# A graph network's node stage: degrees summed on ScalarE and GpSimd, dinv and the flag behind the residual

## What was changed

VectorE's first operations of the node stage (cast of the last row, sum over the 50 blocks, maximum, flag, `dinv`) leave their place at the head of the stage. ScalarE casts the row; GpSimd adds its 50 blocks pairwise in seven adds; maximum, flag and `dinv` stay on VectorE, behind the residual and ahead of the second layer norm. `beta` is added to `x` in the setup stage, where it was added to the layer norm's result in the node stage. At the head of the propagation the factor HI = 16 is multiplied into `dinv` (125x50) and no longer into `yn` (125x2400).

```diff
--- before.py
+++ after.py
@@ -446,6 +446,9 @@
                     v.tensor_copy(rows[:, :, H:H + 1], mult[:, :].unsqueeze(2))
                     link(v.tensor_tensor(rows[:, :, 0:H], hn[:, :, :], mult[:, :].unsqueeze(2).to_broadcast([TE, LO, H]),
                                          ALU.mult))
+                    v.wait_ge(loaded_weights, 16 * WEIGHTS)
+                    link(v.tensor_tensor(xn[:, :, :], xn[:, :, :], beta_b[0:TE, :].unsqueeze(1)
+                                         .to_broadcast([TE, LO, H]), ALU.add))
                     v.wait_ge(tile_found, 16 * (QG + 1))
                     for c in range(QG + 1):
                         link(v.tensor_scalar(below[:, 0:TE], found[:, c, :], group_node[:, c:c + 1], 0.0, ALU.is_lt,
@@ -518,6 +521,8 @@
             last_row = nodes.enter_context(nc.sbuf_tensor("last_row", [DP, NG // DP, LO, GN], F8))
             last_row_f = nodes.enter_context(nc.sbuf_tensor("last_row_f", [DP, NG // DP, LO, GN], F32))
             degree = nodes.enter_context(nc.sbuf_tensor("degree", [DP, NG // DP, GN], F32))
+            half_sums = nodes.enter_context(nc.sbuf_tensor("half_sums", [DP, NG // DP, LO // 2, GN], F32))
+            row_cast, summed = sem("row_cast"), sem("summed")
             degree_rows = nodes.enter_context(nc.sbuf_tensor("degree_rows", [LO, TE], F32))
             biggest = nodes.enter_context(nc.sbuf_tensor("biggest", [DP, 1], F32))
             ps_degree = nodes.enter_context(nc.psum_tensor("ps_degree", [P, 512], F32))
@@ -540,9 +545,27 @@
 
                 @block.scalar
                 def _(a):
+                    a.wait_ge(row_in, 16)
+                    a.activation(last_row_f[:, :, :, :].rearrange("p g j d -> p (g j d)"),
+                                 last_row[:, :, :, :].rearrange("p g j d -> p (g j d)"), ACT.Copy).then_inc(row_cast, 1)
                     root(a, 2)
                     root(a, 3)
                     root(a, 4)
+
+                @block.gpsimd
+                def _(p):
+                    def add(out, a, b, n):
+                        p.tensor_tensor(out, a, b, ALU.add).then_inc(summed, 1)
+                        p.wait_ge(summed, n)
+                    p.wait_ge(row_cast, 1)
+                    add(half_sums[:, :, :, :], last_row_f[:, :, 0:25, :], last_row_f[:, :, 25:50, :], 1)
+                    add(half_sums[:, :, 0:12, :], half_sums[:, :, 0:12, :], half_sums[:, :, 12:24, :], 2)
+                    add(half_sums[:, :, 0:6, :], half_sums[:, :, 0:6, :], half_sums[:, :, 6:12, :], 3)
+                    add(half_sums[:, :, 0:3, :], half_sums[:, :, 0:3, :], half_sums[:, :, 3:6, :], 4)
+                    add(half_sums[:, :, 0, :], half_sums[:, :, 0, :], half_sums[:, :, 1, :], 5)
+                    add(half_sums[:, :, 2, :], half_sums[:, :, 2, :], half_sums[:, :, 24, :], 6)
+                    p.tensor_tensor(degree[:, :, :], half_sums[:, :, 0, :], half_sums[:, :, 2, :], ALU.add
+                                    ).then_inc(degree_ready, 1)
 
                 @block.tensor
                 def _(t):
@@ -553,24 +576,6 @@
 
                 @block.vector
                 def _(v):
-                    v.wait_ge(row_in, 16)
-                    link(v.tensor_copy(last_row_f[:, :, :, :].rearrange("p g j d -> p (g j d)"),
-                                       last_row[:, :, :, :].rearrange("p g j d -> p (g j d)")))
-                    v.tensor_reduce(degree[:, :, :], last_row_f[:, :, :, :].rearrange("p g j d -> p g d j"), AX.X,
-                                    ALU.add).then_inc(degree_ready, 1)
-                    link(v.tensor_reduce(biggest[:, :], last_row_f[:, :, :, :].rearrange("p g j d -> p (g j d)"), AX.X,
-                                         ALU.max))
-                    link(v.tensor_scalar(flags[0:DP, 4:5], biggest[:, :], float(FINE), None, ALU.is_ge))
-                    v.sem_inc(flags_ready, 1)
-                    v.wait_ge(flag_mm, 1)
-                    link(v.tensor_reduce(flag_f[:, 1:2], ps_flag[0:1, 0:5], AX.X, ALU.add))
-                    link(v.tensor_copy(flag_i[:, 1:2], flag_f[:, 1:2]))
-                    v.wait_ge(degree_mm, 1)
-                    link(v.tensor_scalar(stat[:, 0, :], ps_degree[0:TE, 0:LO], 1.0, None, ALU.add))
-                    v.sem_inc(root_asked, 1)
-                    roots[0] += 1
-                    v.wait_ge(root_done, roots[0])
-                    link(v.reciprocal(dinv[:, :], stat[:, 1, :]))
                     link(v.tensor_scalar(stat[:, 0, :].unsqueeze(2), agg[:, :, H:H + 1], 1e-8, None, ALU.max))
                     link(v.reciprocal(stat[:, 1, :], stat[:, 0, :]))
                     link(v.tensor_tensor(work[:, :, :], agg[:, :, 0:H], bc(stat[:, 1, :]), ALU.mult))
@@ -578,9 +583,21 @@
                     layer_norm(v, hn[:, :, :], work[:, :, :], sq1[:, :, :])
                     link(v.tensor_tensor(work[:, :, :], work[:, :, :], gamma_b[0:TE, :].unsqueeze(1)
                                          .to_broadcast([TE, LO, H]), ALU.mult))
-                    link(v.tensor_tensor(work[:, :, :], work[:, :, :], beta_b[0:TE, :].unsqueeze(1)
-                                         .to_broadcast([TE, LO, H]), ALU.add))
                     link(v.tensor_tensor(xn[:, :, :], xn[:, :, :], work[:, :, :], ALU.add))
+                    v.wait_ge(row_cast, 1)
+                    link(v.tensor_reduce(biggest[:, :], last_row_f[:, :, :, :].rearrange("p g j d -> p (g j d)"), AX.X,
+                                         ALU.max))
+                    link(v.tensor_scalar(flags[0:DP, 4:5], biggest[:, :], float(FINE), None, ALU.is_ge))
+                    v.sem_inc(flags_ready, 1)
+                    v.wait_ge(degree_mm, 1)
+                    link(v.tensor_scalar(stat[:, 0, :], ps_degree[0:TE, 0:LO], 1.0, None, ALU.add))
+                    v.sem_inc(root_asked, 1)
+                    roots[0] += 1
+                    v.wait_ge(root_done, roots[0])
+                    link(v.reciprocal(dinv[:, :], stat[:, 1, :]))
+                    v.wait_ge(flag_mm, 1)
+                    link(v.tensor_reduce(flag_f[:, 1:2], ps_flag[0:1, 0:5], AX.X, ALU.add))
+                    link(v.tensor_copy(flag_i[:, 1:2], flag_f[:, 1:2]))
                     layer_norm(v, xn[:, :, :], hn[:, :, :], sq1[:, :, :])
                     link(v.tensor_scalar(hn[:, :, :], hn[:, :, :], 0.0, None, ALU.max))
 
@@ -1712,6 +1729,7 @@
     kept = dead[:, 0:CG * GB // 4].bitcast(F8).rearrange("p (o g j d) -> p o g j d", o=1, g=CG, j=LO)
     more = dead[0:TE, CG * GB // 4:CG * GB // 4 + LO * H].rearrange("p (j f) -> p j f", j=LO)
     chunk = sb("chunk", [P, RING, CG, LO, GN], F8)
+    high = sb("high", [TE, LO])
     y_parts = sb("y_parts", [TE, 2, LO, 2 * H], F16)
     yn = sb("yn", [TE, LO, H])
     scale = sb("scale", [TE, 2, LO])
@@ -1837,8 +1855,8 @@
         link(v.tensor_tensor(scale[:, 0, :], dinv[:, :], dinv[:, :], ALU.mult))
         link(v.tensor_scalar(scale[:, 0, :], scale[:, 0, :], 1.0 - ALPHA, None, ALU.mult))
         link(v.tensor_scalar(scale[:, 1, :], dinv[:, :], (1.0 - ALPHA) / HI, None, ALU.mult))
-        link(v.tensor_tensor(yn[:, :, :], hn[:, :, :], bc(dinv[:, :]), ALU.mult))
-        link(v.tensor_scalar(yn[:, :, :], yn[:, :, :], HI, None, ALU.mult))
+        link(v.tensor_scalar(high[:, :], dinv[:, :], HI, None, ALU.mult))
+        link(v.tensor_tensor(yn[:, :, :], hn[:, :, :], bc(high[:, :]), ALU.mult))
         for c in range(NC):
             split(0, QT * c, tiles(c))
         link(v.tensor_scalar(more[:, :, :], yn[:, :, :], ALPHA, None, ALU.mult))
```

## The computation

```python
h = relu(layernorm(x))
# layer 1
gate = silu(edge_attr @ W1.T + b1) @ W2.T + b2 + adapt_logit
msg  = gate * h[dst] * (cw * mult[dst])[:, None]
agg  = segment_sum(msg, src) / clip(segment_sum(mult[dst], src), 1e-8)[:, None]
x    = x + layernorm(h + agg) * gamma + beta
# layer 2
h    = relu(layernorm(x))
deg  = 1 + segment_sum(ones, dst)
dinv = rsqrt(deg)
y = h
for _ in range(5):
    y = 0.2 * segment_sum(dinv[row] * dinv[col] * y[row], col) + 0.8 * h
out = x + y
```

## The kernel as it stood

| what | us |
|---|---|
| time, median of 3 runs (lowest to highest) | 3473.17 (3467.19 to 3477.11) |
| the profiled execution's own time | 3461.75 |
| its span in the trace | 3459.8 |
| busy: PE / DVE / ACT / POOL | 2691.0 / 2612.6 / 2114.1 / 1638.7 |
| node stage: first DMA issue of its block to first issue behind the branch | 2662.91 to 2726.76 |
| first and last matmul of the propagation | 2737.13 to 3454 |

### Its profile

The page is one execution under the profiler, slowest core; times in us unless marked ns, Lnnn a source line. Parts: engine busy times, 40 slices in busy tenths (PEclk is TensorE's granted clock), DMA queues, the critical chain, the costliest instruction groups (busy, mean ns, idle before and its releaser), DMA issues. The chain is left out here.

```text
span 3459.8 us, 81889 instructions
## 1 busy us (share of the span) xinstructions
PE 2691.0 (78%) x18617; PEld 1840.4 (53%) x18617; DVE 2612.6 (76%) x9563; ACT 2114.1 (61%) x5087; POOL 1638.7 (47%) x1677
## 2 busy tenths in 40 slices
PE   2418888888888777788888777866665399999999
PEld 1205556555655555566655555545564266666666
DVE  3839999999999999999999999979998711111110
ACT  1008888888888888888888888878886000000000
POOL 0717777777777777777777777750000000000000
PEclk9859999999999999999999999987766699999999
DMA  9964454444444544445544455435553466666765
GB/s 220 402 227 115 116 122 116 123 116 121 117 122 116 123 116 123 117 121 118 120 119 119 120 119 120 117 102 150 150 148 106 177 274 246 276 262 243 279 248 198
DMA packets 429642, 557.67 MB, mean 161 GB/s; under 512 B 202974, under 2 KB 414095, under 8 KB 416524
## 3 DMA queue, kind: packets, MB, share of 16 engines
q1 hardware_dynamic: 306239, 447.04, 43.5%
q10 hardware_dynamic: 69457, 61.43, 5.7%
q0 software_dynamic: 53856, 48.03, 4.5%
HBM read 412.56 MB, written 143.70 MB: 161 GB/s over the span
## 5 line engine op out<-in xcount | busy, mean ns | idle before, releaser
L748 POOL DMA_INDIRECT msg_tab<-msg,target x1600 | 1556.2, 973 | 511.9 <-issue 348.9
L814 PE MATMUL ps_rows<-window,dst_t 128*128 128x168 bf16 x4800 | 465.9, 255 | 294.7 <-DVE msg L1065 294.6
L1792 PE MATMUL ps_prop<-chunk,y_parts 125*96 125x504 fp8e4 (+1 forms) x3000 | 622.4, 367 | 0.0
L918 ACT ACTIVATE gate<-ps_gate,adapt_cw,edge_cols 125x48 f32<-125x48 f32 x1600 | 515.2, 397 | 120.7 <-DVE adapt_cw L1101 111.4
L814 PEld LDWEIGHTS ps_rows<-window,dst_t 128*128 128x128 bf16 x4800 | 386.2, 106 | 349.0 <-DVE msg L1065 346.8
L1089 DVE TENSOR_SCALAR code_hot<-code_iota,code_in 128x400 bf16<-128x400 f16 x1800 | 517.3, 323 | 0.0
L1792 PEld LDWEIGHTS ps_prop<-chunk,y_parts 125*96 125x96 f16 x3000 | 361.2, 123 | 237.2
L1820 DVE TENSOR_TENSOR t<-ps_node,yn 125x192 f32<-125x192 f32 (+1 forms) x65 | 22.8, 350 | 585.9 <-PE ps_node L1770 585.9
L1804 ACT ACTIVATE sums_t<-ps_prop 96x500 f32<-96x500 f32 (+1 forms) x65 | 36.8, 566 | 696.8 <-PE ps_prop L1792 696.8
L1095 DVE SCALAR_TENSOR_TENSOR junk_z<-free_idx,ztype,ps_rows 125x119 bf16<-125x119 f32 x1600 | 460.4, 335 | 0.2 <-DVE ztype L1077 0.2
L844 PE MATMUL ps_count<-code_hot,hi_hot 128*128 128x400 bf16 x1800 | 409.6, 336 | 6.3 <-DVE code_hot L1089 4.5
(11 more groups left out here) (229 smaller groups left out, 4216.2 us busy)
## 6 DMA issues: line engine op xcount, KB each, us to landing
chunk<-counts SPq DMA_DIRECT2D x55, 3150.0 KB, 10.3
dst_keys<-dst_rows SPq DMA_DIRECT2D x200, 250.0 KB
parts_in<-msg_tab SPq DMA_DIRECT2D x400, 125.0 KB, 2.2
hi_keys<-hi_rows SPq DMA_DIRECT2D x200, 244.1 KB
counts<-slab ACTq DMA_DIRECT2D x200, 200.0 KB
msg_tab<-zeros SPq DMA_DIRECT2D x30, 1225.0 KB, 26.0
attr<-in_edge_attr_dram SPq DMA_DIRECT2D x200, 156.2 KB
msg_tab<-msg,target POOLq DMA_INDIRECT x1600
```

The source lines that it names most:

```text
L748: p.indirect_dma_start(msg_tab[i], bass.IndirectOffsetOnAxis(ap=target[:, par, i:i + 1], axis=0), msg[:, par, i, :], None).then_inc(scatte ...
L814: m = t.matmul(ps_row[:, g, GW * (i % RB):GW * (i % RB + 1)], dst_t[:, par, TE * i:TE * i + P], window[:, par, k, :], start=(k == 0), stop ...
L918: m = a.activation(gate[:, par, i, 0:H], ps_gate[0:TE, H * i:H * i + H], ACT.Identity, bias=adapt_cw[:, par, i:i + 1], scale=cw_c[:, bass. ...
L1792: m = t.matmul(ps[0:2 * H, n % BANKS, 0:w], y_parts[:, s % 2, j, :], source[:, :, j, :], start=(j == 0), stop=(j == LO - 1))
```

## Forecast, written ahead of the run

The prediction took one serial chain on VectorE to bound the kernel where the change acts. Its terms, -14.9 + 3.5 + 1.0 = -10.4 us, gave 3463 us, between 3456 and 3470.

## Timing with the edit

The kernel needs nearly the same time, 0.36% less.

The changed kernel takes 3457.51 us in the median (3452.02 to 3462.84), the kernel before, timed beside it, 3470.78 us (3467.19 to 3477.11). The ratio is 0.9964 with a 95% interval of 0.9947 to 0.9981: 12.5 us faster, between 6.6 and 18.4.

The account below looks back on a forecast made before the run.

Parts of the forecast that it names:

- VectorE begins 17.4 us earlier: Node stage: VectorE's work on `agg` can begin at about 2663 instead of 2680.33, 17.4 us off the chain.
- the beta add leaves 2.7 us: Node stage: the beta add leaves VectorE's chain, which takes off 2.7 us.
- maximum, flag and `dinv` add 5.2 us behind the residual: Node stage, before second layer norm: maximum adds 3.5 us, small operations for flag and `dinv` an estimated 1.7.
- the small operations: Node stage, between residual and second layer norm: VectorE's operations for flag and `dinv`, estimated at 1.7 us.
- GpSimd's adds give back 3.5 us: Node stage: GpSimd's seven adds, about 8 us, and VectorE shut each other out; 3.5 us of delay counted.
- the moved beta add fits into an idle of the setup but holds up GpSimd's gathers by about 1 us: Setup: the add fits an 8.26 us idle but may delay GpSimd's gathers by at most 2.7 us; 1 counted.
- the factor brings nothing: Propagation's head: factor 16 gives VectorE about 1.2 us, but TensorE waits for the load of counts, so nothing.
- The sum: Whole kernel: -14.9 us net in the node stage, +3.5 for GpSimd's adds, +1.0 in the setup: -10.4 us.
- The case in which GpSimd's adds do not disturb VectorE at all: Node stage: GpSimd's adds cost VectorE nothing, and the kernel takes 3458 us; no chance of its own given.

## Looking back

### Why the prediction was right, and where its terms were off

The main cause of the measured gain is that a serial head left VectorE's chain in the node stage (counted from the first DMA issue of its block to the first issue behind the branch). Before, VectorE waited for the last row of `counts`, cast it, summed it, took flag and `dinv`, and came to the residual only 17.4 us after the stage began. After the change it comes to it after 0.04 us, while ScalarE casts and GpSimd sums beside it. The stage falls from 63.85 to 52.20 us, and since nothing else runs in it and TensorE's propagation behind it takes the same time (733.04 and 733.81 us), this comes off the end. It takes both halves, the order and the engines. With only beta and the factor moved the stage took 60.88 us and the time did not change beyond its noise (ratio 0.9995, from 0.9980 to 1.0009). With VectorE's own cast and sum moved behind the residual as well, it took 57.25 and the time fell by 4.9 us (1.0 to 8.3). With ScalarE and GpSimd doing them in the old place instead, it took 63.71, for VectorE waited 8.23 us for the degrees. So of the 8.68 us from 60.88 to 52.20 the order alone gives 3.63, the engines alone cost 2.83, and only the two together give the whole.

Point by point:

- That VectorE begins 17.4 us earlier: 17.38 by the traces.
- That the beta add leaves 2.7 us: 2.69.
- That maximum, flag and `dinv` add 5.2 us behind the residual: 5.83. The maximum is 3.49 as taken; the small operations had been put at 1.7 us without rows for it and are 2.34. In the kernel before, the stretch from the maximum's end (2677.89) to the work on `agg` (2680.33) was already 2.44. The term lacked a wait: TensorE has the flag's matmul ahead of the transpose of the degrees. The degrees' last DMA was issued at 2695.80, and with ScalarE and GpSimd doing cast and sum in the old place the transpose followed that issue by 1.62 us. Here it ran only at 2707.47, behind the flag, and VectorE waited 0.72 us for it. The other order on TensorE was not tried.
- That GpSimd's adds give back 3.5 us: 2.59, so the term was too large by 0.9. The mechanism was the one named. VectorE's 50-column mean operation took 1.30 us and ended 0.05 us after the first add; its square took 4.14 us, against 0.19 and 2.66 with the adds left out. Where VectorE came first, it was GpSimd that waited: the five middle adds took 9.15 us, and 4.33 with VectorE idle. VectorE lost far less than the length of the adds, since its two reductions (2.65 us each) ran beside them at full speed. The time of the adds had been estimated at 8 us from an iota at 2.6 ns for an element; with VectorE at a reduction or idle beside them they took 8.37. That this came so close is partly luck: another iota of the kernel before, 1500 elements in 1.99 us, would have given 1.3 ns and 4 us, and the adds' own rows (1600 elements in 3.57 us, 64 in 0.32) come to about 2.1 ns for an element and 0.2 us for each add, an estimate from these two.
- That the moved beta add fits into an idle of the setup but holds up GpSimd's gathers by about 1 us: one gather took 2.39 us, where the next ones take 0.94 or 0.95, in every run with the add there, and ended 0.8 us after the add did. 1.45 us by that row. The setup as a whole does not show it: with the add it ended 1.49 to 5.61 us later than before, in five single executions of the same setup code.
- That the factor brings nothing: the first part of `y_parts` is ready 5.15 us after the load's issue and not 6.38, but TensorE's first matmul comes 10.49 us after that issue (10.37 before), and waits for that load in both.

The sum was -10.4 us. With the terms as measured it is -17.38 - 2.69 + 5.83 + 2.59 + 1.45 = -10.2. The small operations and the gather were put 1.1 us too low, the contention 0.9 too high, and the two nearly cancel, which is luck. The measured 12.5 us (6.6 to 18.4) holds this sum; the 2.3 us between them are within the interval, and no run assigns them to a cause. The predicted 3463 us lies 5.5 us over the measured 3457.51 also because it was counted from a median of 3473.17; beside the changed kernel the kernel before had 3470.78. In the later batch of the four experiments, where the changed kernel did not run, the kernel before had 3466.81 over 25 executions; so the middle of the interval, 12.5 us, is not to be read to a microsecond.

The case in which GpSimd's adds do not disturb VectorE at all had been put at 3458 us; with the setup's 1 us kept, the same sum gives 3459.3. The measured 3457.51 lies under both, though the disturbance was there and cost 2.59 us: the end time alone cannot tell the two cases apart, and the stage's rows do.

The rule that fits the contention is in the Trainium skill, page "SBUF — State Buffer", section "Who interferes with whom": VectorE and GpSimd share a pair of ports, taken for a whole instruction by whichever issues first, and VectorE needs it for two operands in SBUF (against a GpSimd instruction that reads SBUF) and in its two-port modes, which `tensor_scalar` can enter, but not for `tensor_reduce`. The trace agrees in these parts: the two-input square waited 1.48 us, the one-input `tensor_scalar` 1.11 us, the reductions 0. The Trainium skill's "GPSIMD Engine Reference", section 3.1, measures GpSimd's two-input float32 add at 4497 ns for 2048 elements, 2.2 ns each; the first add here took 3.57 us for 1600, which is also 2.2.

### What to carry to other kernels

Where one engine's serial chain bounds a stage, what its later part alone needs (here `dinv` and a flag) belongs beside the earlier part, on engines that stand idle; moving the work to slower engines without moving the wait cost 2.83 us (a stage of 63.71 against 60.88), moving the wait without the work gave 3.63, and both gave 8.68. Work given to GpSimd beside VectorE is priced by what VectorE runs meanwhile: here reductions lost nothing, a two-input operation 1.48 us and a `tensor_scalar` 1.11. A change of 0.3% is read from the stretch that it touches, not from the ends of two profiled executions.

### What was not expected

The edge stage, with the same code, took from 2432.20 to 2456.25 us in six profiled executions, twice the size of the gain; the execution with the shortest node stage (49.60 us) had the longest time of them. Which waits make this spread was not looked into.

A GpSimd instruction's record includes the time that it is shut out: the five middle adds read 9.15 us in the changed kernel and 4.33 with VectorE idle, for the same work. A record of GpSimd beside a busy VectorE is therefore no price for the work.
